# Six projection loads of a fused vision-transformer layer, issued by ScalarE in place of SyncE

## The edit

The function that issues the six loads moves from SyncE's program to ScalarE's, with the same destinations, sources and semaphore. On SyncE it was called after `load_weight(1)` and before `load_x(3)`; on ScalarE it is called between `x_high(1)` and `x_high(2)`.

```diff
@@ sync @@
-            def load_proj():
-
-                for dst, src in PROJ_IN:
-                    sp.dma_start(dst, src).then_inc(S["proj_in"], 16)
-
...
             load_weight(0)
             load_weight(1)
-            load_proj()
             load_x(3)
             load_x(4)
             load_qkv()
@@ scalar @@
+            def load_proj():
+
+                for dst, src in PROJ_IN:
+                    act.dma_start(dst, src).then_inc(S["proj_in"], 16)
+
...
             w_high(1)
             w_high(2)
             x_high(1)
+            load_proj()
             x_high(2)
             normalise1(0)
             normalise1(1)
```

## The program it belongs to

```python
h = patchify(x) @ W.T + b                           # 128 images x 196 tokens, 768 -> 256
ln = layernorm(h)
lq, lk, lv = split(ln[..., :128] @ w_lqkv + b_lqkv)
local_out = causal_attn(lq, lk, lv) @ w_lproj + b_lproj
cg = (ln.reshape(B, T // 4, 4 * 256) @ w_comp + b_comp)[..., 128:]
gq, gk, gv = split(cg @ w_gqkv + b_gqkv)
global_out = repeat(causal_attn(gq, gk, gv) @ w_gproj + b_gproj, 4)
g = softmax(concat(local_out, global_out) @ w_gate + b_gate)
h = h + concat(g[0] * local_out, g[1] * global_out)
z = layernorm(h)
h = h + bitlinear(silu(bitlinear(z, w_gate)) * bitlinear(z, w_up), w_down)
```

## Where the time went without the edit

| What | us |
|---|---|
| median of 3 runs | 358.92 (357.45 to 360.29) |
| profiled execution, its time | 358.82 |
| its span, slowest core (all: 354.2 to 357.0) | 357.0 |
| TensorE busy | 316.5 (89%) |
| VectorE / ScalarE / GpSimd busy | 271.4 / 245.1 / 197.1 |
| TensorE busy in 0 to 20 us | 9.47 of 20.00, DMA share 0.85 |
| TensorE busy in 20 to 36 us | 13.02 of 16.00, DMA share 0.82 |
| TensorE busy in 36 to 60 us | 23.27 of 24.00 |
| TensorE busy in 280 to 320 / 320 to 357 us | 32.83 of 40.00 / 24.12 of 37.00 |

### Profiler output for the unedited kernel

One profiled execution on the slowest core, in us unless ns is written; L12 is line 12 of the kernel. 1 busy time (PEld: TensorE's weight loads), 2 busy tenths in 40 slices (PEclk: granted clock), 3 DMA queues, 4 the chain that ended last, 5 costly groups with the idle time before them and its releaser, 6 DMA issues. The chain is left out here.

```text
span 357.0 us, 9495 instructions; the slowest of 8 cores (354.2 to 357.0 us)
## 1 busy us (share of the span) xinstructions
PE 316.5 (89%) x3248; PEld 245.6 (69%) x3248; DVE 271.4 (76%) x731; ACT 245.1 (69%) x509; POOL 197.1 (55%) x420
## 2 busy tenths in 40 slices
PE   0959999999999999999999999999999998857854
PEld 0939988788887678778848776888767766623432
DVE  0697886668288997867699888843999986888980
ACT  3224653245657899997678883667579999668962
POOL 6031798865558521498967875464745222474233
PEclk9976999999999999999999999999999999967988
DMA  7997878532534323269804556245251324202462
GB/s 198 235 236 270 174 146 176 133 51 80 130 83 119 40 86 62 55 123 123 184 26 100 92 134 115 45 95 92 68 117 25 61 60 91 32 15 52 83 132 67
DMA packets 57457, 37.55 MB, mean 105 GB/s; under 512 B 37074, under 2 KB 53442, under 8 KB 57026
## 3 DMA queue, kind: packets, MB, share of 16 engines
q1 hardware_dynamic: 57410, 36.95, 47.3%
HBM read 15.02 MB, written 3.21 MB: 51 GB/s over the span
## 5 line engine op out<-in xcount | busy, mean ns | idle before, releaser
L2635 DVE TENSOR_REDUCE nmax<-bank 68x2 f32<-68x392 f32 (+2 forms) x104 | 57.3, 591 | 4.4 <-PE bank L686 1.5
L805 PE MATMUL bank<-w_up,zt 128*128 128x512 bf16 (+1 forms) x200 | 51.9, 399 | 4.7 <-ACT zt L2033 3.1
L1978 ACT ACTIVATE pt<-bank 128x392 f32<-128x392 f32 (+2 forms) x112 | 45.5, 471 | 8.2 <-PE bank L721 3.3
L582 PE MATMUL bank<-w_hi,x_hi 128*128 128x256 f32 (+1 forms) x150 | 40.9, 307 | 9.2 <-ACT w_hi L1882 8.7
L2508 DVE TENSOR_TENSOR prod<-bank,sg 128x512 f32<-128x512 f32 (+1 forms) x50 | 33.1, 682 | 10.0 <-ACT sg L2044 9.9
L585 PE MATMUL bank<-w_lo,x_hi 128*128 128x256 f32 (+1 forms) x150 | 39.4, 297 | 0.4 <-DVE w_lo L2508 0.4
L805 PEld LDWEIGHTS bank<-w_up,zt 128*128 128x128 bf16 (+1 forms) x200 | 18.6, 101 | 27.5 <-issue 7.7
L582 PEld LDWEIGHTS bank<-w_hi,x_hi 128*128 128x128 f32 (+1 forms) x150 | 30.5, 203 | 9.8 <-ACT x_hi L1890 8.7
L2044 ACT ACTIVATE sg<-bank,au 128x512 f32<-128x512 f32 (+1 forms) x50 | 33.3, 694 | 3.8 <-PE bank L805 3.6
L3357 POOL TENSOR_TENSOR x_lo<-xt,x_hi 128x768 fp32r<-128x768 f32 (+1 forms) x18 | 33.4, 1861 | 0.9 <-ACT x_hi L1890 0.8
L1890 ACT CAST x_hi<-xt 128x768 fp32r<-128x768 f32 (+1 forms) x25 | 20.4, 821 | 18.6 <-DMA xt<-in_x 14.5
(11 more groups left out here) (170 smaller groups left out, 889.7 us busy)
## 6 DMA issues: line engine op xcount, KB each, us to landing
xt<-in_x SPq DMA_DIRECT2D x24, 384.0 KB, 4.8
qs<-part SPq DMA_DIRECT2D x48, 98.0 KB, 3.6
ks<-part SPq DMA_DIRECT2D x48, 98.0 KB, 3.7
out<-res SPq DMA_DIRECT2D x24, 128.0 KB, 2.0
gks<-gpart SPq DMA_DIRECT2D x24, 49.0 KB, 2.2
gqs<-gpart SPq DMA_DIRECT2D x24, 49.0 KB, 2.4
prod<-in_ffn_gate SPq DMA_DIRECT2D x1, 1024.0 KB, 13.9
pr_room<-in_ffn_up SPq DMA_DIRECT2D x1, 1024.0 KB, 15.6
```

The costliest lines, as they stand in the source:

```text
L582: mm(o, x_hi[:, t % XB, k, 0:n], w_hi[:, k, :], start=(k == 0), stop=False)
L805: m = mm(bank[b][0:n, :], zt[:, t % 2, k, 0:n], w_up[:, k, c:c + HALF], start=(k == 0), stop=(k == 1))
L1978: act.activation(dst, src, ACT.Exp, scale=HD ** -0.5).then_inc(S["exp_ready"], 1)
L2635: dve.tensor_reduce(o, i, AX_X, ALU.max, negate=True).then_inc(S["s_read"], 1)
```

## Timing with the edit

New time over old: 1.0092, so slower.

| | us |
|---|---|
| before, median of 4 runs | 358.84 |
| after, median of 4 runs | 362.85 |
| ratio after / before | 1.0092, 95% interval 1.0061 to 1.0123 |
| after, profiled execution: its time / its span | 362.44 / 360.6 |
| spans of its 8 cores | 355.5 to 360.6 (before: 354.2 to 357.0) |

The kernel became 0.92% slower, which is 3.3 us of 358.84.

What follows compares the result with a forecast made beforehand. The prediction took the first 36 us to be bound by the start-up chain, with TensorE waiting for ScalarE and VectorE. A delay of 1.4 us less 0.1 us of waiting saved gave 358.9 + 1.3, about 360.2 us, range 357.6 to 363.3.

Steps and rivals of the forecast that it cites:

- What bounds the stretch, and that a delay there is carried to the end: First 36 us: bound by the start-up chain, TensorE waiting for ScalarE and VectorE; TensorE nearly full afterwards, so delays mostly persist.
- SyncE's earlier x loads gain little: SyncE, freed of 7.05 us of issues, sends x loads at about 9 us; ScalarE had waited only 0.29 us for x.
- ScalarE's six issues take 5 us: On ScalarE between the conversions of tiles 1 and 2: six issues take 5 us, so tile 2 is converted 3.1 us late.
- Of that, 1.4 us reach the moments and the normalisation: VectorE's moments come 2.7 us late, 1.05 and 0.2 us are slack; 1.4 us remain for moments, normalisation, setup and embedding 3.
- The loads are no longer waited for: ScalarE's waits for the last projection load (0.69 us before) and x (0.29 us): 0.1 us of waiting saved in the sum.
- A second queue may add a little to the weight loads: Weight loads, sharing DMA with a second queue, may add a little; no separate size given.
- best case: ScalarE's issues under 3.5 us: delay vanishes in slack, earlier x and projection loads save 0.98 us of waiting, giving 357.9 us.
- the range's upper end: Whole kernel: issues of 7 us on ScalarE, as on SyncE, give 362.3 us, more if the queue fills; range to 363.3.
- Within 1%: Whole kernel's time within 1% of before: chance 0.76, against 0.06 for faster and 0.18 for slower by over 1%.

## Review

### Why the time lay in the range and the reason was wrong

**Main cause.** The kernel became 0.92% (3.3 us) slower since the last of the six loads, issued by ScalarE, landed at 28.1 us in place of 23.0 (medians over the cores), and ScalarE and TensorE stood at the setup step for it: 3.99 and 3.27 us on the slowest core, before embedding 3. The setup step is the first user of these loads. With that step moved behind x tiles 3 and 4 the changed kernel took 359.04 us, and the kernel before with the same move 358.98. And with ScalarE's issues moved behind its conversion of tile 2, so that they hold up no tile, the load landed at 28.2 us and the kernel was still 0.85% slower than before.

**Why it landed late.** Not because it went out later: with the six loads kept on SyncE but issued one x tile later, the last went out at 13.4 us and landed at 23.8 us, while ScalarE's, issued at 14.5, landed at 28.1. That a second queue lands it late is thus shown; the way it does so is argued from the records. On SyncE's queue the six small loads landed ahead of what was issued behind them: before the change the last at 23.0 us, x tile 3 at 24.6, x tile 4 at 26.3 and the QKV weight at 26.8. On a queue of their own they ran beside these, and the large ones landed first: tile 3 at 22.0, tile 4 at 23.4, the QKV weight at 24.3, the last small load at 28.1 (medians). The later issue is only part of that, for in the run on SyncE the last small load, issued at 13.4, still landed ahead of tile 4, issued at 14.0 and landed at 25.3. While both queues had work, the records show them nearly in step, packet for packet. The DMA view of the changed kernel's slowest core, 19 to 20 us:

```profile
q1 hardware_dynamic: 64, 0.28, 81.2%
q10 hardware_dynamic: 63, 0.03, 11.6%
```

and of its core 5, 17 to 18 us:

```profile
q1 hardware_dynamic: 119, 0.32, 88.0%
q10 hardware_dynamic: 119, 0.01, 7.6%
```

The same number of packets each, with SyncE's packets taking seven times as long or more. The six loads are 1120 packets (three of the loads hold 1 or 2 KB in all), 70 for each of 16 DMA engines: from the first issue at 11.0 to the landing at 29.7 us that is 0.27 us for each. The Trainium skill, in "DMA: Bandwidth & Descriptors", section "Queues, rings and completion order", says that each DMA engine goes round the queues that have work, one packet at a time; the counts above agree. They say nothing on the start: on the slowest core no packet of ScalarE's queue is recorded from 11 to 15 us, though its first issue was at 11.00, and on every core 3.7 to 5.4 us pass in this way. Why is open, but it does not explain the last load's lag: the first of the six landed 9.0 us after its issue on ScalarE's queue and 9.3 us on SyncE's in the run with the later issue, the last 14.1 against 10.4 us (medians).

**The prediction, step by step.**
- *What bounds the stretch, and that a delay there is carried to the end.* Right: from the first projection matmul to the end of the slowest core it was 320.56 us before and 320.58 after.
- *SyncE's earlier x loads gain little.* Right for this kernel: on the slowest cores tile 3 went out at 9.72 in place of 12.68 us, and nothing was gained, since the setup step stands ahead of it. What released it was the low part of tile 0, not of tile 1 as the prediction has it; tile 4, which waits for tile 1's, went out at 12.85 in place of 17.23. With the setup step moved behind these tiles the earlier loads did count: ScalarE no longer waited for tile 3, 2.07 us on the slowest core without the change.
- *ScalarE's six issues take 5 us.* Near: 4.0 us on the slowest core (11.00 to 15.03), and tile 2 was converted 2.6 us late there (15.16 against 12.52), 3.1 having been forecast. The prediction let the issues begin when the conversion of tile 1 ends; the first of them began with it, at 11.00 us, and 0.83 us of the issues cost ScalarE nothing.
- *Of that, 1.4 us reach the moments and the normalisation.* About right in size: the first normalisation came 0.76 us late on the slowest core and 1.7 us in the median over the cores. But this, the whole of the forecast slowdown, was not the path that set the end. With the issues moved behind tile 2, the normalisation was back at 21.0 us and the time stayed 0.85% (0.51 to 1.19%) above that of before. With 2.8 us of copies on ScalarE in place of the issues, and the loads left on SyncE, tile 2 came 1.3 us late and the first projection matmul only 0.4 us.
- *The loads are no longer waited for.* This is the step that failed. In its sum the prediction took 0.1 us of waiting as saved, and in its best case the whole 0.69 us wait for the last projection load, as if loads of which the last goes out 3.8 us later (14.5 against 10.7), in a second queue, would land in time. It gave no landing time for them. The last landed 5.1 us later, and in place of 0.1 us saved there was a wait of 3.99 us on the slowest core. Before the change the load landed 0.69 us after the setup step wanted it on the slowest core, and on the median core about 1 us ahead of it (23.0 us, setup at 24.0): there was no slack for a landing 5 us later.
- *A second queue may add a little to the weight loads.* There was a loss beside the second queue, but the loads that had it were the small ones in that queue; the QKV weight landed 2.5 us sooner than before (24.3 against 26.8).

The sum said +1.3 us and the measured change was +3.3. That 362.85 us fell into the range to 363.3 was luck: the range's upper end was set for issues of 7 us on ScalarE, which did not occur. "Within 1%", the likeliest class, held with a ratio of 1.0092, close to its edge.

### What to carry to other kernels

When a load moves to another engine's queue, ask first when it lands and which row waits for it, and only then what its issue costs the engine; a wait above zero before means no slack. Here many small packets in a second queue advanced nearly one for one with the large packets of the first, and so lost the place ahead of the bulk that they had in a single queue. Issued early they may hold the bulk back instead: with ScalarE issuing the six loads before all else the kernel was 1.2% slower than before (0.3 to 2.1%), for which the cause is argued and the size rough. Where late landing can't be avoided, try to move the consumer: the setup step two tiles later brought the changed kernel back to 359.04 us.

### What was not expected of the hardware

- While both had work, two queues on the same DMA engines advanced by nearly equal counts of packets, whatever their size: 64 and 63 in one microsecond, with 0.28 and 0.03 MB, and 438 and 459 in 4.2 us, with 1.15 and 0.11 MB.
- The same load took 10.1 us to land when it was issued at 13.51 us on SyncE's queue, behind large loads, and 15.2 us when issued at 14.52 us on ScalarE's queue, which held only small loads.
- The first packet of ScalarE's queue was recorded 3.7 to 5.4 us after its first issue (8 cores) with the issues between tiles 1 and 2, and 1.2 to 2.0 us after it with ScalarE issuing first of all.
- ScalarE's issues took 0.39 to 0.93 us each, while before the change, on SyncE, the six took 0.66 to 2.27 us each (both on the slowest core).
